# First maxima of a latent attention: small products split and spread over the bursts, and filler products in the waits

### What is the reference?

```python
mod = (_silu(L0_c) @ L0_wmod).reshape(L0_c.shape[0], 6, 1, -1)          # shifts, scales, gates; the same for layer 1
h = _layernorm(x, axis=-1) * (1 + ca) + sa
q_blhd = jnp.einsum('bld,dhk->blhk', h, Wq)
latent_bll = jnp.einsum('bld,dc->blc', h, Wkv_down)                      # LD = 32
k_blhd = jnp.einsum('blc,chk->blhk', latent_bll, Wk_up)
v_blhd = jnp.einsum('blc,chk->blhk', latent_bll, Wv_up)
attn = jnp.einsum('bqhd,bkhd->bhqk', q_blhd, k_blhd) / 8
attn = softmax(where(mask, attn, neg_inf), axis=-1)
y_blhd = jnp.einsum('bhqk,bkhd->bqhd', attn, v_blhd)
x = x + ga * jnp.einsum('bqhd,hdo->bqo', y_blhd, Wout)
```

### Which lines change?

The latent rows are made in four parts behind bursts 3 to 6, the gate products in two halves behind bursts 1 and 2, and the value weights in two halves behind bursts 7 and 8. VectorE copies the modulations after burst 3's reduction and the latents after burst 7's; the chain of small operations on the gates stays in step 1. `keep_clock` multiplies a stored f16 query tile by itself (128 columns by 512) into bank 1, whose content nobody reads: 8 times before `turn_max(0)`, 3 times while ScalarE negates, and 8 times after the first burst of group 1, while the maxima are placed.

```diff
-            def latent_rows():
-                pe.wait_ge(N["h"], norm_count(0, "h", NC))
-                for i in range(NT):
+            def latent_rows(part):
+                if part == 0:
+                    pe.wait_ge(N["h"], norm_count(0, "h", NC))
+                for i in range(4 * part, 4 * part + 4):
                     m = mm(bankY[:, i * C0:(i + 1) * C0], hT[:, i * P:(i + 1) * P], wkv[:, 0, :], start=True, stop=True)
-                m.then_inc(S["latO_product"], 1)
...
+            def value_weights(half):
+                if half == 0:
+                    pe.wait_ge(S["w_attn_loaded"], 32)
+                    pe.wait_ge(S["gates_moved"], 1)
+                for g in (2 * half, 2 * half + 1):
...
+            def gate_products(half):
+                if half == 0:
+                    pe.wait_ge(S["gate_loaded"], 32)
+                m = modulations(*((2, 7), (7, 12))[half])
+                if half == 1:
+                    m.then_inc(S["mod_product"], 1)
+
+            def keep_clock(n):
+
+                for i in range(n):
+                    mm(bank[1][:], q_hi[0][:, 0, 0:P], q_hi[0][:, 0, 0:CH], start=True, stop=True)
...
                 for q in later_q_of(m - 1):
                     queries(*q)
+                if 1 <= m < 3:
+                    gate_products(m - 1)
+                if 3 <= m < 7:
+                    latent_rows(m - 3)
                 if m == NB - 2:
-                    latent_rows()
-                    value_weights()
+                    value_weights(0)
                 if m == NB - 1:
+                    value_weights(1)
+                    pe.wait_ge(S["q_staged"], 2 * NG - 2)
+                    keep_clock(8)
                     turn_max(0)
+                    keep_clock(3)
                     pe.wait_ge(S["neg_max_ready"], 1)
-            gate_products()
-            pe.wait_ge(S["q_staged"], 2 * NG - 2)
+            keep_clock(8)
             pe.wait_ge(S["lat_ready"], NC)
...
                 if m == 0:
                     latents(2)
                     latents(3)
+                if m == 3:
+                    move_gates()
+                if m == NB - 2:
+                    copy_latents()
                 if m == NB - 1:
                     copy_weights()
```

More of the change, by code:

```diff
@@ L640, in _ @@
             latents(1)
-            def latent_rows():
-                pe.wait_ge(N["h"], norm_count(0, "h", NC))
-                for i in range(NT):
+            def latent_rows(part):
+                if part == 0:
+                    pe.wait_ge(N["h"], norm_count(0, "h", NC))
+                for i in range(4 * part, 4 * part + 4):
                     m = mm(bankY[:, i * C0:(i + 1) * C0], hT[:, i * P:(i + 1) * P], wkv[:, 0, :], start=True, stop=True)
-                m.then_inc(S["latO_product"], 1)
-            def value_weights():
-                pe.wait_ge(S["w_attn_loaded"], 32)
-                for g in range(H0 // GR):
+                if part == 3:
+                    m.then_inc(S["latO_product"], 1)
+            def value_weights(half):
[3 more added lines that the diff above has]
+                for g in (2 * half, 2 * half + 1):
                     for j in range(GR):
@@ L654, in value_weights @@
                                start=True, stop=True)
[L655 to L660, removed]
+                if half == 1:
+                    m.then_inc(S["vo_product"], 1)
+            def gate_products(half):
+                if half == 0:
+                    pe.wait_ge(S["gate_loaded"], 32)
+                m = modulations(*((2, 7), (7, 12))[half])
+                if half == 1:
+                    m.then_inc(S["mod_product"], 1)
+            def keep_clock(n):
+                for i in range(n):
+                    mm(bank[1][:], q_hi[0][:, 0, 0:P], q_hi[0][:, 0, 0:CH], start=True, stop=True)
             def burst(m):
@@ L741, in sums @@
                 if pp == 0:
-                    pe.wait_ge(S["gates_moved"], 1)
+                    pe.wait_ge(S["vo_ready"], 1)
                 if kb == 0 and c == 1 and 0 <= g - 2 < TAIL:
@@ L756, in _ @@
                     queries(*q)
+                if 1 <= m < 3:
+                    gate_products(m - 1)
+                if 3 <= m < 7:
+                    latent_rows(m - 3)
                 if m == NB - 2:
-                    latent_rows()
-                    value_weights()
+                    value_weights(0)
                 if m == NB - 1:
+                    value_weights(1)
+                    pe.wait_ge(S["q_staged"], 2 * NG - 2)
+                    keep_clock(8)
                     turn_max(0)
+                    keep_clock(3)
                     pe.wait_ge(S["neg_max_ready"], 1)
-            gate_products()
-            pe.wait_ge(S["q_staged"], 2 * NG - 2)
+            keep_clock(8)
             pe.wait_ge(S["lat_ready"], NC)
             pe.wait_ge(S["latO_ready"], 1)
-            pe.wait_ge(S["vo_ready"], 1)
             for t in range(STEPS + SUM_LAG):
@@ L1359, in _, with move_gates, gates @@
                     .then_inc(N["h"], 1)
-            def gates():
+            def move_gates():
                 dve.wait_ge(S["mod_product"], 1)
                 V.tensor_copy(modf[:, 2 * B:12 * B], bankM[:, 2 * B:12 * B]).then_inc(S["gates_moved"], 1)
+            def gates():
                 dve.wait_ge(S["gates_moved"], 1)
@@ L1407, in _, with copy_latents, copy_weights @@
             latents(1)
-            def copy_weights():
+            def copy_latents():
                 dve.wait_ge(S["latO_product"], 1)
                 V.tensor_copy(latO[:], bankY[:].rearrange("p (n c) -> p n c", c=C0)).then_inc(S["latO_ready"], 1)
+            def copy_weights():
                 dve.wait_ge(S["vo_product"], 1)
```

### Where does the old version spend its time?

The page is one execution under the profiler, slowest core; times in us unless marked ns, Lnnn a source line. Parts: engine busy times, 40 slices in busy tenths (PEclk is TensorE's granted clock), DMA queues, the critical chain, the costliest instruction groups (busy, mean ns, idle before and its releaser), DMA issues.

```text
span 743.3 us, 11274 instructions
## 1 busy us (share of the span) xinstructions
PE 646.6 (87%) x4210; PEld 258.6 (35%) x4210; DVE 451.3 (61%) x539; ACT 457.8 (62%) x803; POOL 354.2 (48%) x360
## 2 busy tenths in 40 slices
PE   8787889899999999998787699977989789799996
PEld 7344222222222222222244245532434333344442
DVE  2765566566675766630165668765596487568674
ACT  4652367576757675767363556665765876765773
POOL 4170367677686767687700367200342333233442
PEclk9995599999999999999988989986999999999999
DMA  8113025000000000000020000000000000000001
GB/s 198 43 43 86 1 54 118 1 2 2 1 2 1 2 1 1 2 1 1 1 114 0 0 2 0 1 0 1 0 1 0 1 1 0 1 0 1 15 14 29
DMA packets 12114, 13.84 MB, mean 19 GB/s; under 512 B 3504, under 2 KB 8224, under 8 KB 11680
## 3 DMA queue, kind: packets, MB, share of 16 engines
q1 hardware_dynamic: 12064, 13.18, 7.3%
HBM read 5.77 MB, written 1.05 MB: 9 GB/s over the span
## 4 chain that ended last, share of the span: by engine, by line
PE 57%; DVE 20%; ACT 11%; issue 7%; POOL 4%; POOLq 0%; ACTq 0%; DVEq 0%
PE stT L964 7%; PE bankY L729 7%; PE bank L713 7%; PE bank L988 7%; ACT probs L1116 5%; DVE part_max L1428 5%; PE bankM L746 4%; DVE hid L1720 3%; PE stT L680 3%; PE stT L857 3%; PE stT L684 2%; DVE hidh L1725 2%; POOL hidh L532 2%; DVE row_max L1435 1%; ACT hidh L1286 1%
## 5 line engine op out<-in xcount | busy, mean ns | idle before, releaser
L1428 DVE TENSOR_REDUCE part_max<-stT 128x4 f32<-128x2048 f32 (+2 forms) x80 | 147.8, 1864 | 89.5 <-PE stT L684 58.2
L532 POOL TENSOR_TENSOR hidh<-hid,hidh 128x1024 f16<-128x1024 f32 x32 | 76.1, 2378 | 185.6 <-ACT hidh L1286 185.6
L1116 ACT ACTIVATE probs<-bank 128x512 f32<-128x512 f32 (+2 forms) x256 | 112.1, 491 | 67.4 <-PE bank L713 64.5
L713 PE MATMUL bank<-q_st,lat 97*128 97x512 f16 (+3 forms) x384 | 108.0, 344 | 15.1 <-ACT probs L1116 7.7
L1720 DVE TENSOR_TENSOR hid<-bankY,hid 128x1024 f32<-128x1024 f32 x64 | 78.3, 1223 | 65.0 <-PE bankY L975 57.4
L988 PE MATMUL bank<-hidh,w2h 128*128 128x512 f16 x384 | 94.9, 383 | 19.2 <-DVE hidh L1725 10.5
L964 PE MATMUL stT<-xnh,w1h 128*128 128x512 f16 x384 | 95.1, 385 | 0.0
L1286 ACT ACTIVATE hidh<-hid 128x1024 f16<-128x1024 f32 x64 | 67.1, 1049 | 16.9 <-DVE hid L1720 16.4
L488 POOL TENSOR_TENSOR probs<-probs 128x768 f32<-128x768 f32 (+1 forms) x32 | 67.1, 2096 | 21.2 <-PE bankY L729 21.2
L1281 ACT ACTIVATE hid<-stT 128x1024 f32<-128x1024 f32 x64 | 65.1, 1016 | 18.3 <-PE stT L964 18.3
L713 PEld LDWEIGHTS bank<-q_st,lat 97*128 97x128 f16 x384 | 28.8, 98 | 120.6 <-ACT probs L1116 70.0
(11 more groups left out here) (294 smaller groups left out, 947.5 us busy)
## 6 DMA issues: line engine op xcount, KB each, us to landing
q_st<-xc SPq DMA_DIRECT2D x8, 256.0 KB, 5.2
w<-in_w SPq DMA_DIRECT2D x2, 1024.0 KB, 5.8
x_rows<-in_x SPq DMA_DIRECT2D x4, 256.0 KB, 3.4
q_st<-q_hi SPq DMA_DIRECT2D x16, 64.0 KB, 2.0
q_st<-q_hi SPq DMA_DIRECT2D x8, 128.0 KB, 2.5
q_st<-sq SPq DMA_DIRECT2D x4, 256.0 KB, 5.2
out<-x_rows SPq DMA_DIRECT2D x4, 256.0 KB, 2.3
wq_wo<-in_wqT SPq DMA_DIRECT2D x1, 512.0 KB, 6.8
```

The source lines that it names most:

```text
L532: pool.tensor_tensor(hidh[:, u % HH, 1, :], hid[:, u % HB, :], hidh[:, u % HH, 0, :], ALU.subtract)\
L713: mm(bank[e % 2][:, 0:CH - q0], lat[0:97, bq * L + kb * P:bq * L + (kb + 1) * P], q_st[0:97, GR * g + j, c * CH + q0:(c + 1) * CH], start= ...
L1116: A(probs_of(t)[:, j, 0:width], bank[e % 2][:, 0:width], ACT.Exp).then_inc(S["exp_done"], 1)
L1428: last = V.tensor_reduce(part_max[:, :, u:u + 1], heads_max[:, :, at:at + width], AX.X, ALU.max)
```

### How long did it take before?

| | |
|---|---|
| measured | 745.3 us, median of 3 (745.29 to 749.03) |
| profiled execution | 744.98 us, span 743.3 us |
| busy share: PE, DVE, ACT, POOL | 87%, 61%, 62%, 48% |
| PE clock, 40 slices of 18.6 us | `9995599999999999999988989986999999999999` |
| clock from 58.0 to 90.0 us | 0.50 in every stretch read |
| clock in 92 to 94, and in 94 to 96 us | 0.84, 1.00 |
| last reduction of group 0's maxima | VectorE at 59.08, 2.36 us long |
| first true scores (L713) | begin at 67.30 us |

### Faster or slower?

Change in run time: -0.77%.

The changed kernel takes 740.65 us (median of 9 runs, 739.67 to 742.68), the kernel before 745.3 us (median of 9 beside them, 743.63 to 749.03). The ratio is 0.9923 with a 95% interval of 0.9904 to 0.9941: faster by 0.8%, 4.65 us between the medians. The profiled execution took 739.67 us with a span of 737.9 us, against 744.98 and 743.3 us.

The account below looks back on a forecast made before the run. The prediction took TensorE to bound this stretch by its work order and its clock. Scores beginning 4.5 us earlier plus about 9 us in the eight steps gave 13.5 us, so 732 us, range 725 to 741.

Parts of the forecast that it names:

- lead-in: From first burst to first true scores: scores begin at about 62.8 us instead of 67.3, a gain of 4.5 us.
- The delay that the moved products add between the bursts: Behind bursts 1 to 6: small products overrun slack of 0.3 to 0.7 us each, about 2.5 to 3 us new delay.
- the gain of 9 us between the first scores and the second turning: Eight steps, if the clock holds: some 27 us, not 36.5; 24 at 3.0 us each, plus gates' chain and turning.
- weak link: Steps 0 to 2: TensorE waits for ScalarE and VectorE, its clock may stay low; only some 5 us gained, about 740.
- the rest follows in series: Behind the second turning: the whole gain of 13.5 us reaches the kernel's end.

### Why was the prediction right on the side and wrong on the size?

The forecast was 732 us, 13 us faster, with a range of 725 to 741 us. Measured were 740.65 us against 745.3 us, 4.65 us faster, ratio 0.9923 (0.9904 to 0.9941): inside the range, at its slow end, with about a third of the forecast gain.

**The main cause of the gain is the order of the small products, not the products that keep TensorE busy.** With the latent rows and value weights spread over the bursts, but the gate products still behind the first placing and no fillers, the lead-in (the way from the first burst to the first true scores) fell from 39.92 to 35.05 us. Moving the gate products too gave 33.08 us. With the 19 fillers, as in the change, it was 33.40 us. With the fillers alone taken out of the changed kernel it took 739.2 us (ratio to before 0.9903, 0.9871 to 0.9934), no slower than with them, and its trace is 6.8 us shorter than that of the kernel before: the lead-in gives 6.85 us, and steps 0 to 8, the two groups behind them and the last stage are within 0.2 us of the kernel before. Fillers in the old order were not tried.

- **The lead-in was foreseen, and undersized.** The prediction took 4.5 us for the start of the first scores; they began 6.3 us earlier (60.98 against 67.30 us), or 6.5 us counted from the first burst. The delay that the moved products add between the bursts was put at 2.5 to 3 us; counted from the first burst, burst 7 came 1.6 us later. The last burst was to gain 5.8 us behind burst 7; it gained 4.9 (3.11 instead of 8.00 us behind it). With these terms the prediction's 4.5 us leave only 1.2 to 1.7 us for the gate products; from the turning to the scores it took 2.93 us instead of 5.58, a gain of 2.65 us, since they no longer stood there.
- **The step that failed is the gain of 9 us between the first scores and the second turning**, reckoned as eight steps of 3.0 us at full clock, and 3 us for the chain on the gates and the turning. The stretch went from 36.55 to 34.02 us, a gain of 2.5 us. Two things were wrong with it.
  - The count and the rate. The turning stands behind the scores of step 8, so the stretch holds nine steps, not eight; and the 3.0 us were the mean of twelve steps with nine bursts, where steps 0 to 7 alone hold eight, each with a reduction of 2.3 us on VectorE. In the kernel before, the same nine steps of the next group, with six bursts, took 26.91 us at full clock (112.84 to 139.75 us), the turning included. With VectorE's chain on the gates moved to step 13 and fillers in the waits, TensorE's clock was 1.00 all through the first nine steps, and they still took 29.88 us, not 27 (and the kernel 0.9862 of the time before, where the forecast's 732 us are 0.982). Of the 3.0 us between the two, 2.7 lie in the first five steps, where the two additional bursts stand; that these are the reason was not tried by itself.
  - The clock. The sum took it that it holds. It held over the first placing, but fell at 66 and at 76 us, behind waits of 0.8 to 1.4 us for VectorE's reductions ahead of the bursts of steps 1 to 4. The chain of 2.75 us on the gates in step 1 makes only one of these four waits: moved to step 13, nothing else changed, it left the waits of steps 1, 3 and 4 as they were (0.79, 1.34, 1.39 us), and took away that of step 2 (1.38 us); the fall at 76 us did not come in its trace, and the stretch took 30.58 us. How long the clock stays low is not the same in every execution: in another trace of the same code up to the second turning it was at 0.50 from 68 to 84 us, and the stretch took 34.77 us. The prediction named the clock as its weak link and gave about 740 us for that case, near the 740.65 measured; but it reached that figure with a lead-in that was 2 us too small and without the losses told next, so the match is in part luck.
- **A loss that was not in the sum.** The forecast said that the gain reaches the end as the rest follows in series. The next group took 37.48 us instead of 35.90, with a dip of the clock from 96 to 100 us behind the 2.03 us wait for the maxima. In the trace without the fillers that dip was absent and the group took 35.89 us: what the fillers gained in steps 0 to 8 (36.35 to 34.02, 2.33 us) was mostly gone again with their own place (0.41 us) and this dip (1.59 us). With more fillers in the waits of that turning and the next, the two groups took 35.91 and 35.90 us instead of 37.48 each, and the kernel 737.5 us (ratio 0.9875, 0.9843 to 0.9906), so the dips come with these waits. At the third turning all seven traces with the wait of 2.0 us have a dip behind it, the kernel before included, and the one with the wait filled has none. At the second turning not every such wait brings one: of the same seven traces three have it (the changed kernel, the one with fillers ahead of the bursts of steps 1 to 4, and the one with the gate products put back and no fillers), and four do not (the kernel before, the one without fillers, and the two with the chain in step 13). What decides that is open, and so is whether the fillers of the change brought this dip.
- **A rest stays open.** In the profiled executions the last stage, from the first product with the routed experts' second weights to the end, took 223.44 us against 221.89, which is 1.55 us of the gain that failed to reach the end. It took 221.8 to 221.9 us in four traces (the kernel before; without fillers; with fillers in the steps; with fillers at the turnings) and 223.4 to 223.6 us in the other four, with a dip of the clock between 580 and 600 us in these and between 640 and 660 us in those. No code of the change is there; what decides it was not tried. Differences of under 2 us between two of these kernels are therefore not to be read from the whole time of one trace.

On the clock's two levels (1.2 and 2.4 GHz, shown as 0.50 and 1.00) the trace agrees with the Trainium skill, "TensorE: Matmul & The Clock Gate", section "What's actually happening": it has low speed as the default, which activity releases. In the kernel without fillers TensorE's clock fell behind a stretch in which it was busy for 0.08 of 2 us, was at 0.50 from 60 to 84 us, and rose to 1.00 at about 85 us, behind four microseconds in which it was busy all the time.

### What carries over to other kernels?

First take work out of the order ahead of a hand-over: that alone brought this change's gain, and fillers can only hold what is there. A rate read from one stretch may be used in another only if the other holds as many hand-overs a step, and the steps are counted up to the very instruction that ends the stretch; here nine reductions in twelve steps became eight in nine. Take the same steps of a later group as the measure where there is one. Count what a filler gains over the next waits too, since the clock that it holds can be lost at the next one that is left unfilled, and look at what the moved work meets at its new place: the gates' chain cost TensorE a wait in step 13 as it had in step 1.

### What did the runs show of the hardware that was not expected?

VectorE's smallest operations can be held until a GpSimd operation that runs beside them ends. Ahead of the first turning, the maximum of two 32-column tiles in SBUF took 0.19 us with GpSimd idle; ahead of the second it took 1.51 us. Timelines of the kernel after, VectorE and then GpSimd:

```profile
57.80 0.19 DVE L1456 TENSOR_TENSOR row_max<-part_max 128x32 f32<-128x32 f32 x1
...
93.43 1.51 DVE L1456 TENSOR_TENSOR row_max<-part_max 128x32 f32<-128x32 f32 x1
```

```profile
92.54 2.35 POOL L488 TENSOR_TENSOR probs<-probs 128x1024 f32<-128x1024 f32 x1 [1.62 <-PE bankY L741]
```

It ended at 94.94 us and GpSimd's sum at 94.89 us, and TensorE's wait of 2.03 us for the maxima ends there: 1.3 us of that wait are this meeting. In another kernel, with fillers ahead of the bursts of steps 1 to 4, a product of 4 columns in the gates' chain took 1.67 us instead of 0.16 in the same way. The Trainium skill, "SBUF — State Buffer", section "Who interferes with whom", says that a VectorE instruction with two inputs in SBUF contends with a GpSimd one that reads SBUF; its section "Terms" says that the pair of ports they share is locked for the full instruction and that the loser blocks fully. Both cases agree. With the chain in step 13 a `tensor_scalar` of 4 columns, with one such input, took 1.68 us instead of 0.17, while GpSimd ran a sum from 107.91 to 109.76 us; by "Who interferes with whom" this operation can also take the shared ports in one of its modes, which no run here tells apart.

TensorE's clock fell while its rows showed it busy for the whole time, in the kernel before, during the 32-column products between 52 and 56 us. The same products in four parts of 0.97 us, each between queries of 512 columns and a burst, left it at 1.00. That the split, and not what else stands around the products, is the reason was not tried by itself.
